# Selective-scan and squared-ReLU FFN layer: DRAM tensors in plain layouts, and the output projection evacuated by ScalarE

**Profile.** One profiled execution on the slowest core, in us unless ns is written; L12 is line 12 of the kernel. 1 busy time (PEld: TensorE's weight loads), 2 busy tenths in 40 slices (PEclk: granted clock), 3 DMA queues, 4 the chain that ended last, 5 costly groups with the idle time before them and its releaser, 6 DMA issues.

```text
span 2048.8 us, 14848 instructions; the slowest of 8 cores (2033.6 to 2048.8 us)
## 1 busy us (share of the span) xinstructions
PE 1380.1 (67%) x5768; PEld 616.0 (30%) x5768; DVE 896.4 (44%) x933; ACT 332.5 (16%) x392; POOL 21.3 (1%) x42
## 2 busy tenths in 40 slices
PE   0544465324298849884987589658966895798598
PEld 0211155301143314331433134223422342343243
DVE  1777778745612271237124521552163317313410
ACT  1111122111131013102300230022003200310220
POOL 0000000000000000000000000000000000000000
PEclk9766677656699879996998699879977997899799
DMA  6232244341031513241324123412431151224123
GB/s 128 103 115 110 116 171 185 121 147 41 0 123 62 185 41 124 81 166 41 124 85 162 62 103 112 175 42 83 161 127 62 63 193 53 82 103 185 39 106 144
DMA packets 28180, 221.43 MB, mean 108 GB/s; under 512 B 4512, under 2 KB 4512, under 8 KB 5568
## 3 DMA queue, kind: packets, MB, share of 16 engines
q1 hardware_dynamic: 21296, 167.79, 23.0%
q0 software_dynamic: 6816, 52.69, 7.2%
HBM read 189.28 MB, written 33.55 MB: 109 GB/s over the span
## 4 chain that ended last, share of the span: by engine, by line
PE 57%; DVE 27%; issue 6%; ACT 4%; DMA 4%; DVEq 0%; POOL 0%; ACTq 0%; POOLq 0%; SPq 0%
PE pb L906 22%; PE pb L961 21%; PE pb L764 5%; PE pb L354 3%; DVE tls L617 2%; DVE tls L875 2%; PE pb L436 2%; DVE xnb L627 2%; DVE xnb L885 2%; DMA woT_b<-woT 2%; DVE cb L380 2%; DVE sqbuf L547 2%; DVE cb L381 2%; PE pb L555 1%; DMA wsl<-wprojT 1%
## 5 line engine op out<-in xcount | busy, mean ns | idle before, releaser
L906 PE MATMUL pb<-xnb,wcmb_st 128*128 128x512 bf16 x2048 | 474.9, 397 | 136.7 <-DVE but L653 82.6
L961 PE MATMUL pb<-r2b,wproj_st 128*128 128x512 bf16 x2048 | 443.9, 379 | 3.0 <-DMA wproj_st<-wproj_sc 2.0
L906 PEld LDWEIGHTS pb<-xnb,wcmb_st 128*128 128x128 bf16 x2048 | 206.3, 101 | 405.7 <-issue 185.1
L961 PEld LDWEIGHTS pb<-r2b,wproj_st 128*128 128x128 bf16 x2048 | 200.1, 98 | 245.5 <-issue 4.7
L936 DVE TENSOR_TENSOR r2b<-r2b 128x4096 bf16<-128x4096 bf16 x32 | 73.4, 2293 | 389.7 <-ACT r2b L927 389.7
L979 DVE TENSOR_TENSOR xn<-xn,pb 128x512 f32<-128x512 f32 x64 | 44.0, 688 | 368.2 <-PE pb L961 368.2
L927 ACT ACTIVATE r2b<-pb 128x512 bf16<-128x512 f32 x256 | 152.1, 597 | 291.5 <-PE pb L906 291.4
L764 PE MATMUL pb<-yb,woT_b 128*128 128x512 bf16 x512 | 127.4, 412 | 17.8 <-DVE yb L743 12.9
L852 ACT ACT_TABLE_LOAD x8 | 10.3, 1283 | 703.5 <-DVE statB L846 703.5
L555 PE MATMUL pb<-xb,ones_b 128*128 128x512 bf16 x64 | 27.4, 606 | 120.7 <-DVE xb L548 120.7
L304 PE MATMUL pb<-GTb,v_b 16*128 16x512 bf16 x64 | 22.1, 450 | 113.7 <-DVE wr L311 113.6
(11 more groups left out here) (108 smaller groups left out, 1127.5 us busy)
## 6 DMA issues: line engine op xcount, KB each, us to landing
wcmb_st<-wcmb_sc SPq DMA_DIRECT2D x64, 1024.0 KB, 4.8
wproj_st<-wproj_sc SPq DMA_DIRECT2D x64, 1024.0 KB, 4.9
x_s<-xT POOLq DMA_DIRECT2D x8, 2048.0 KB, 8.1
yT<-xn POOLq DMA_DIRECT2D x8, 2048.0 KB, 9.4
wsl<-wfcT SPq DMA_DIRECT2D x4, 2048.0 KB, 8.1
wslB<-wfcT SPq DMA_DIRECT2D x4, 2048.0 KB, 8.7
wcmb_sc<-wr POOLq DMA_DIRECT2D x8, 1024.0 KB, 4.1
wsl<-wprojT SPq DMA_DIRECT2D x4, 2048.0 KB, 8.7
```

The costliest lines, as they stand in the source:

```text
L906: i2 = te.matmul(pb[b][:], wcmb_st[:, hs % 2, dc, (hc % 4) * 128:(hc % 4 + 1) * 128], xnb[:, p, dc], start=(dc == 0), stop=(dc == DCH - 1))
L961: i2 = te.matmul(pb[b][:], wproj_st[:, oc % 2, kc, :], r2b[:, kc], start=(kc == 0), stop=(kc == hch - 1))
```

**Old kernel.**

| What | Value |
|---|---|
| Time, median of 3 runs | 2048.42 us (2047.68 to 2050.97) |
| Time of the profiled execution | 2050.29 us |
| Its span on the slowest core (core 2) | 2048.8 us |
| Spans of the 8 cores | 2033.6 to 2048.8 us |
| Granted clock, mean of the cores | 0.820 to 0.828 |
| Busy: PE, DVE, ACT, POOL | 67%, 44%, 16%, 1% |
| Chain that ended last | PE 57%, DVE 27%, issue 6%, ACT 4%, DMA 4% |
| Landing of a 2 MB `wprojT` slice, median | 8.7 and 8.0 us |
| Landing of `xT` and `yT`, 2 MB each | 8.1 and 9.4 us |

**Reference program.**

```
# x: 16 sequences x 2048 tokens x 1024; N = 16; hidden 4096; _layernorm without affine
def attn(x):                                   # called on layernorm(x)
    delta = sigmoid(x @ W_t.T + b_t) * 0.99 + 0.01
    Bu = x @ W_b.T + b_b
    h = scan(h <- exp(A * delta) * h + Bu)      # along the tokens, 16 states
    y = h @ W_c.T + b_c + x * D
    return y @ W_o.T + b_o
def bitlinear(x, w):                           # scale: row mean of |w|; ternary weights
    return x @ (clip(round(w / scale), -1, 1) * scale).T
def ffn(x):                                    # called on layernorm(x)
    h = bitlinear(x, w_fc) + gate * (x @ v.T @ fast_b.T @ u.T)
    return bitlinear(relu(h) ** 2, w_proj)
x = x + attn(layernorm(x)); x = x + ffn(layernorm(x))
```

**Patch.** It does two things. The DRAM tensors `xT`, `yT`, `wfcT` and `wprojT` get the plain two-dimensional layouts in place of the tiled ones, and the transfers pick their slice by a strided view. A partition of a slice then lies in DRAM in runs of 512 elements (2 KB) for `xT`, `yT` and `wfcT`, and of 128 elements (512 bytes) for `wprojT`, where it lay in one run of 16 KB; the tiles on the chip are as they were. And each W_o chunk is evacuated from PSUM by ScalarE, with the bias, into `tls`; VectorE then adds the residual from there, in two groups of four chunks, each group after a wait for all its evacuations. TensorE's wait for a free bank is on ScalarE now.

```diff
--- before.py
+++ after.py
@@ -34,10 +34,10 @@
 
     nc = bass.Bass("TRN2", target_bir_lowering=False)
 
-    xT = nc.dram_tensor("xT", [spc, tps, 128, DCH, TT], F32, kind="ExternalInput").ap()
-    yT = nc.dram_tensor("yT", [spc, tps, 128, DCH, TT], F32, kind="ExternalOutput").ap()
-    wfcT = nc.dram_tensor("wfcT", [nhs, 128, DCH, TT], F32, kind="ExternalInput").ap()
-    wprojT = nc.dram_tensor("wprojT", [DCH, 128, hch, 128], F32, kind="ExternalInput").ap()
+    xT = nc.dram_tensor("xT", [spc, D, s_len], F32, kind="ExternalInput").ap()
+    yT = nc.dram_tensor("yT", [spc, D, s_len], F32, kind="ExternalOutput").ap()
+    wfcT = nc.dram_tensor("wfcT", [D, h], F32, kind="ExternalInput").ap()
+    wprojT = nc.dram_tensor("wprojT", [h, D], F32, kind="ExternalInput").ap()
     woT = nc.dram_tensor("woT", [D, D], F32, kind="ExternalInput").ap()
     wbtT = nc.dram_tensor("wbtT", [D, 32], F32, kind="ExternalInput").ap()
     wcT = nc.dram_tensor("wcT", [NS, D], F32, kind="ExternalInput").ap()
@@ -204,11 +204,11 @@
 
     def xin_ap(i):
         seq, q = i // tps, i % tps
-        return xT[seq, q]
+        return xT[seq, :, q * TT:(q + 1) * TT].rearrange("(c p) t -> p c t", p=128)
 
     def yout_ap(i):
         seq, q = i // tps, i % tps
-        return yT[seq, q]
+        return yT[seq, :, q * TT:(q + 1) * TT].rearrange("(c p) t -> p c t", p=128)
 
     def _loads(sy):
         for dst, src in [
@@ -332,7 +332,10 @@
         def _ld(sy, hs=hs, wv=wv):
             if hs >= 2:
                 wait(sy, "sync", "s_V", cmp_hist[hs - 2])
-            inc(sy.dma_start(out=wv[:], in_=wfcT[hs]), wldq(hs), 16)
+            inc(sy.dma_start(
+                out=wv[:],
+                in_=wfcT[:, hs * TT:(hs + 1) * TT].rearrange("(c p) h -> p c h", p=128),
+            ), wldq(hs), 16)
         blk.sync(_ld)
         ld_done = ctr[wldq(hs)]
 
@@ -415,7 +418,10 @@
 
         def _ld2(sy, j=j, wv2=wv2):
             wait(sy, "sync", "s_V", cmp_hist[j - 2])
-            inc(sy.dma_start(out=wv2[:], in_=wprojT[os_]), wldq(j), 16)
+            inc(sy.dma_start(
+                out=wv2[:],
+                in_=wprojT[:, os_ * 128:(os_ + 1) * 128].rearrange("(c p) o -> p c o", p=128),
+            ), wldq(j), 16)
         blk.sync(_ld2)
         ld_done = ctr[wldq(j)]
 
@@ -752,35 +758,43 @@
         wod = {}
         V1 = ctr["s_V"]
 
-        STTN = [1, 2, 3, 4, 6, 7, 8, 9]
-
-        def _wo(te, j=j, V1=V1):
+        S1 = ctr["s_S"]
+
+        def _wo(te, j=j, S1=S1):
             wait(te, "tensor", "s_V", yb_done[j])
             for oc in range(DCH):
                 b = 4 + oc % 2
                 if oc >= 2:
-                    wait(te, "tensor", "s_V", V1 + STTN[oc - 2])
+                    wait(te, "tensor", "s_S", S1 + oc - 1)
                 for kc in range(DCH):
                     i2 = te.matmul(pb[b][:], woT_b[:, kc, oc * 128:(oc + 1) * 128],
                                    yb[:, kc], start=(kc == 0), stop=(kc == DCH - 1))
                 wod[oc] = inc(i2, "s_T")
         blk.tensor(_wo)
+
+        def _wo_evac(sc, j=j):
+            wait(sc, "scalar", "s_V", run["tls"])
+            for oc in range(DCH):
+                b = 4 + oc % 2
+                wait(sc, "scalar", "s_T", wod[oc])
+                inc(sc.activation(out=tls[:, oc], in_=pb[b][:], func=AF.Identity,
+                                  bias=bo_s[:, oc:oc + 1]), "s_S")
+        blk.scalar(_wo_evac)
         wo_mm[j] = dict(wod)
 
         sqh = {}
 
-        def _wo_stt(ve, j=j):
+        def _wo_stt(ve, j=j, S1=S1):
             if j >= 2:
                 wait(ve, "vector", "s_out%d" % (j % 2), 16 * ((j - 2) // 2 + 1))
             for g2 in range(2):
+                wait(ve, "vector", "s_S", S1 + 4 * g2 + 4)
+                last = None
                 for q in range(4):
                     oc = 4 * g2 + q
-                    b = 4 + oc % 2
-                    wait(ve, "vector", "s_T", wod[oc])
-                    inc(ve.scalar_tensor_tensor(out=xn32[:, p, oc], in0=pb[b][:],
-                                                scalar=bo_s[:, oc:oc + 1],
-                                                in1=x_s[:, p, oc],
-                                                op0=ALU.add, op1=ALU.add), "s_V")
+                    last = ve.tensor_tensor(out=xn32[:, p, oc], in0=tls[:, oc],
+                                            in1=x_s[:, p, oc], op=ALU.add)
+                inc(last, "s_V")
                 hw = ctr["s_V"]
 
                 def _sqh(ve2, j=j, g2=g2, hw=hw):
@@ -793,7 +807,7 @@
             inc(ve.tensor_copy(out=yb[:], in_=xn32[:, p]), "s_V")
             sqh[2] = ctr["s_V"]
         blk.vector(_wo_stt)
-        wo_stt_done[j] = run["wo_stt"] = ws = ctr["s_V"]
+        wo_stt_done[j] = run["wo_stt"] = run["tls"] = ws = ctr["s_V"]
 
         if j + 2 < nt:
             def _pref(g, j=j, ws=ws):
@@ -1045,12 +1059,9 @@
 
 def make_in_maps(x, An, W_b, b_b, W_c, b_c, Dg, W_t, b_t, W_o, b_o,
                  fast_b, w_fc, w_proj, u, v, gate, spc=SEQ_PER_CORE):
-    h_, nhs_, hch_ = w_fc.shape[0], w_fc.shape[0] // TT, w_fc.shape[0] // 128
     shared = dict(
-        wfcT=np.ascontiguousarray(
-            w_fc.T.reshape(DCH, 128, nhs_, TT).transpose(2, 1, 0, 3)),
-        wprojT=np.ascontiguousarray(
-            w_proj.T.reshape(hch_, 128, DCH, 128).transpose(2, 1, 0, 3)),
+        wfcT=np.ascontiguousarray(w_fc.T),
+        wprojT=np.ascontiguousarray(w_proj.T),
         woT=np.ascontiguousarray(W_o.T),
         wbtT=np.ascontiguousarray(
             np.concatenate([W_b.T, np.repeat(W_t.T, NS, axis=1)], axis=1)),
@@ -1067,14 +1078,11 @@
         dd8=np.ascontiguousarray(Dg.reshape(DCH, 128).T),
     )
     ncores = x.shape[0] // spc
-    s_len = x.shape[1]
-    tps_ = s_len // TT
     in_maps = []
     for c in range(ncores):
         m = dict(shared)
-        xc = x[c * spc:(c + 1) * spc]
         m["xT"] = np.ascontiguousarray(
-            xc.reshape(spc, tps_, TT, DCH, 128).transpose(0, 1, 4, 3, 2))
+            x[c * spc:(c + 1) * spc].transpose(0, 2, 1))
         in_maps.append(m)
     return in_maps
 
@@ -1110,7 +1118,6 @@
 
     out = np.empty((BATCH, S, D), dtype=np.float32)
     for c in range(NCORES):
-        yp = res.results[c]["yT"]
         out[c * SEQ_PER_CORE:(c + 1) * SEQ_PER_CORE] = \
-            yp.transpose(0, 1, 4, 3, 2).reshape(SEQ_PER_CORE, S, D)
+            res.results[c]["yT"].transpose(0, 2, 1)
     return out
```

**After the run.** Change in run time: +1.8%.

The kernel after the change takes 2084.88 us (median of 10 runs), against 2048.9 us before it, measured beside it. The ratio is 1.0179, with a 95% interval of 1.0151 to 1.0206: slower, by 36 us. Three of the ten executions after the change fell in a slower state (2235 to 2276 us) and stand in that median, which is 2083.25 us without them; the ratio is over fast executions alone. The profiled execution's span on the slowest core (core 6) is 2081.7 us, against 2048.8 us; the spans of the eight cores are 2066.0 to 2081.7 us, so both traces have about 15 us between their cores. A single stage is therefore best read as a mean of the eight cores. A mean span is shorter than the time of the slowest core, which the metric counts.

A forecast was written before the change was run, and what follows sets the result against it. VectorE was taken as the bound between two tiles' FFNs, and load landings as on the path in w_proj's quantization. W_o 14 + w_proj 13 + first x load and last store 3 = 30 us, so 2078 us, 2062 to 2105 in 8 of 10 cases.

The forecast's parts named there:

- the two places named: Between the FFNs of two tiles (W_o), 14 us for 8 tiles, and the quantization of w_proj, 13 us.
- The step on the W_o tail: Behind each tile's last W_o chunk: evacuation, hand-over and four adds, 3.2 against 0.75 us, 2.5 us more.
- The credit of 0.8 us: W_o stage: TensorE no longer stands before the seventh chunk, returning about 0.8 us; net +1.7 us a tile.
- The step on the w_proj loads: Quantization of w_proj: 512-byte runs make exposed landings 4 to 5 us later, about three times: 13 us.
- The x load: First xT load, exposed at the tiles' start; given 3 us together with the last yT store.
- The other side: Whole kernel: short runs free, ScalarE's quick bank release outweighs the adds, about 2042 us; faster given 0.04.

**Why the prediction was right, and which of its terms were off.**

The main cause of the slowdown is the wait for four evacuated W_o chunks at once. With the move of the evacuation to ScalarE as the only change the kernel took 2072.55 us for 2049.44 us (ratio 1.0119); with VectorE waiting for each chunk instead of for four, and nothing else altered, it took 2056.15 us (1.0038). In the mean of the cores that is 17.8 of the 32.2 us by which the kernel after is slower, a little more than half, and 14.8 of them lie between the first W_o matmul of a tile and its bf16 copy. With ScalarE's table also loaded ahead of time the ratio was 1.0009, not to be told from no change. The layouts account for 8.0 us in the mean; alone they gave a ratio of 1.0053.

**The total.** 2078 us was forecast, within 2062 to 2105; it is 2084.88 us. The direction and the two places named were right, the terms were less so. That the sum came within 6 us of the measured 36 is in part luck: the w_proj loads were given 13 us and cost about 5, while 8 us in the FFN stages were not forecast and W_o and x were given 5 us too little.

**The step on the W_o tail.** It said: behind the last chunk stand an evacuation, a hand-over and four adds, 3.2 us for 0.75, so 2.5 us more. The timeline of the kernel after has 0.69 + 0.1 + 2.50 us there, and from the last W_o matmul to the copy (mean of cores and tiles) it is 6.29 us for 3.76, so this term was right.

**The credit of 0.8 us came back only in part.** It was taken from TensorE standing before the seventh chunk while VectorE squares the first half; the row that it was read from shows 0.61 us idle there. That wait is gone, but ScalarE's table load of 1.28 us stands ahead of the first evacuation, and the third chunk, which waits for that evacuation's bank, starts 0.7 us later in the mean. From the first to the last W_o matmul a tile took 16.01 us before and 15.71 us after, so 0.3 us came back. With one wait for each chunk and the table loaded early it took 15.22 us: then the whole 0.8 us is there. The net was 2.2 us a tile from the first W_o matmul to the copy, 17.8 us in all, where 1.7 and 14 were forecast.

**Missed: the stages behind W_o.** Nothing was forecast for them, and they took 8.1 us. With the evacuation alone they took 7.7 us more, with the layouts alone 1.3 us more. Most of it is in the FFN's first half, 0.6 us a tile, and there it is TensorE's clock. The granted clock of the first 25 us of four FFN first halves, core 6, in the kernel before (columns: us; busy time of each engine; granted clock; DMA share; GB/s):

```profile
748.00:773.00 25.00, 19.33 (x74) 8.11 (x77) 7.62 (x7) 10.32 (x14) 0.00 (x0) 0.86 0.16 52
946.00:971.00 25.00, 19.12 (x74) 8.14 (x77) 7.62 (x7) 10.32 (x14) 0.00 (x0) 0.86 0.16 52
1144.00:1169.00 25.00, 19.25 (x74) 8.12 (x77) 7.57 (x7) 10.33 (x14) 0.00 (x0) 0.86 0.16 53
1342.00:1367.00 25.00, 19.17 (x75) 8.11 (x78) 7.67 (x7) 10.36 (x14) 0.00 (x0) 0.86 0.18 55
```

and in the kernel after, the same core:

```profile
775.00:800.00 25.00, 20.17 (x74) 8.27 (x75) 7.46 (x7) 9.70 (x14) 0.00 (x0) 0.78 0.16 51
976.00:1001.00 25.00, 19.79 (x71) 8.05 (x74) 6.97 (x7) 9.54 (x13) 0.00 (x0) 0.77 0.14 47
1178.00:1203.00 25.00, 20.19 (x75) 8.19 (x76) 7.86 (x7) 9.90 (x14) 0.00 (x0) 0.85 0.18 59
1379.00:1404.00 25.00, 19.88 (x72) 8.16 (x75) 7.21 (x7) 9.78 (x14) 0.00 (x0) 0.78 0.15 48
```

TensorE has the lower of its two levels, 1.2 and 2.4 GHz, for a larger part of this stretch in most tiles, for the same matmuls; one of the four shown, with 0.85, is as before. Over all tiles and cores the mean is 0.82 for 0.86. Ahead of this stretch TensorE stands idle for 13 us before the change and 14 us after it (tiles 2 to 6), and then works and waits by turns. Within it the clock comes up, falls once more and comes up again; on core 6 the second stay at the lower level lasts 3.4 us before, and 6.8 us in the tiles that show 0.77 or 0.78 after. That the shifted start decides this was read from the traces and not tried by itself. It is no fixed price of the evacuation: in the kernel with a wait for each chunk the FFN's first halves took 3.4 us more than before, in the one with the table loaded early 2.8 us, and with only xT and yT in the plain layout 0.7 us less. A further 0.2 us a tile between copy and FFN goes with all the kernels in which ScalarE evacuates (32.4 to 32.7 us for 32.2 in tiles 2 to 7; the first tile, which takes 61.3 to 62.8 us, hides it in the sum). The likely reason is a wait that came with the change: the first layernorm of the next tile now waits for the copy itself, where it waited for something long past (`run["tls"]`). This was not tried by itself.

**The step on the w_proj loads was mis-sized.** It said that a landing is on the path once for every two slices, three times in all, with 4 to 5 us more for each: 13 us. The place is right, the time from the first w_proj load to the end of the quantization grew. But from issue to the start of the absolute value the last six slices took 10.3 us for 8.6 us (mean of the cores, the table load taken off), 1.6 us more and not 4 to 5. Three times that is 4.8 us, and the stage grew by 4.6 us in the mean. On core 6, the slowest after the change, the slices landed in 12.5 us and the stage took 191.1 us, where the other seven took 182.7 to 186.0 us and the slowest core before the change 179.3 us. Why this core's loads were slower is open. Ahead of the stage 2 us came back. The forecast scaled the time of 1024 runs of 128 bytes (4.4 us) with the number of runs, to 12 us, and added room for worse; 4096 runs of 512 bytes landed in 10.1 us in the mean.

**The x load was given 3 us together with the last store.** The load alone took 4.6 us more, the store nothing (65.4 us from the start of the last FFN second half to the end, in every kernel). The reason was not seen in advance: the FFN weight loads that run beside it. With these held back until x had landed, its load took 12.1 us for 16.8.

**The other side.** That the quick release of the banks would outweigh the adds, for 2042 us, did not come true in any run. With the group wait and the table load out of the way, the time from the first W_o matmul to the copy is 157.7 us for 158.2 us in eight tiles: what the quick release returns, 0.8 us a tile, is nearly all spent on the second pass behind the last chunk.

**What to carry to other kernels.**

When an operation is split over two engines, look at what stands behind the last piece: the second engine should take each piece as it comes, since a wait for a group puts the whole group's work at the end. Here that cost 1.8 us in each tile (22.0 us for 20.15), though the engine was busy for less time than before. If ScalarE takes over a function that needs another table, let one tiny instruction of it run where ScalarE is idle. For a transfer, ask not only how long it takes by itself, but which other queue moves at that moment and with how large packets.

**What the runs showed of the hardware.**

- Two queues in flight shared the 16 DMA engines by packets and not by bytes, as far as these runs show. By the trace the packets of the x load are 16 KB in the tiled layout and 4 KB in the plain one, and those of the FFN weight loads beside it are 8 KB in both. With x's packets cut so, the first two x loads landed 5.3 us later (24.2 for 18.9 us), and the untouched weight load beside them 5.2 us sooner (13.4 for 18.6 us); with that neighbour held back the first x load came 4.7 us sooner. At the start of the kernel it is the other queue that loses: the packets of the w_fc loads were cut from 16 KB to 2 KB, the second w_fc slice landed in 32.8 us for 20.6 (means of the cores), and the W_o weights beside it, whose layout was not touched, in 30.8 us for 32.3. The Trainium skill, page "DMA: Bandwidth & Descriptors", section "SWDGE vs HWDGE vs iDMA", says that GpSimd's and SyncE's transfers feed different internal queues of a DMA engine, which takes them in turn. These runs agree with it: in both places the queue whose packets became smaller lost.
- Shorter runs cost a load of 2 MB some time by themselves, and not in proportion to their number. As means of the cores over the last six slices, with the layouts alone, `wprojT` in runs of 512 bytes landed in 10.3 us against 8.4 us before, when its packets were 16 KB. For runs of 2 KB the cost is small and uncertain: `wfcT` landed in 9.3 us against 8.4, where kernels with the tiled layout gave 8.0 to 9.0 us, and x tiles, issued by GpSimd, in 8.5 us for 8.1. The same page, section "Specifications", gives 512 bytes as the least transfer for line rate; here the loads at that size took about a fifth longer than those in packets of 16 KB.
- ScalarE's evacuation of 128x512 f32 from PSUM to f32 in SBUF with a bias took 0.687 us, to bf16 without one 0.597 us; VectorE's evacuation with the residual took 0.749 us, its add of two f32 tiles in SBUF 0.685 us. To leave PSUM to another engine saved VectorE less than a tenth on a single pass; the larger saving in its busy time (39.9 for 47.3 us) comes from the four adds of a group running back to back, 2.50 us for four.
